# A model tower with routed experts on one core: the last segment loads through two queues into four buffer sets, and its chunk table is turned by TensorE

**Profile.** How to read it: one execution, slowest core, us unless ns; L and a number is a source line. 1 busy time by engine, 2 the same in 40 slices (tenths; PEclk the granted TensorE clock), 3 DMA queues, 4 the chain that set the end, 5 groups by cost and what they waited for, 6 DMA issues and landing times.

```text
span 2801.0 us, 32525 instructions
## 1 busy us (share of the span) xinstructions
PE 2494.4 (89%) x9824; PEld 1547.7 (55%) x9824; DVE 1803.6 (64%) x4526; ACT 1583.0 (57%) x2677; POOL 451.3 (16%) x469
## 2 busy tenths in 40 slices
PE   4899999999999999999999989999999998995211
PEld 3456656655666565565665656666666665653111
DVE  4367666666776666676767667777777866765211
ACT  2466666666666666666666646666666665653000
POOL 2101002000100200200200211131142131113222
PEclk9899999999999999999999999999999999996555
DMA  9300000000000000000000121121111102111211
GB/s 201 58 0 16 8 9 19 9 9 10 9 7 8 14 6 9 15 6 9 15 6 9 13 55 36 49 47 36 31 43 38 28 12 50 35 28 44 56 43 31
DMA packets 139490, 78.79 MB, mean 28 GB/s; under 512 B 21860, under 2 KB 134379, under 8 KB 139318
## 3 DMA queue, kind: packets, MB, share of 16 engines
q1 hardware_dynamic: 125366, 60.17, 9.2%
q0 software_dynamic: 13952, 16.54, 3.4%
HBM read 47.35 MB, written 41.62 MB: 32 GB/s over the span
## 4 chain that ended last, share of the span: by engine, by line
PE 85%; SPq 5%; DVE 4%; issue 2%; DMA 2%; ACT 2%; POOL 0%; POOLq 0%; DVEq 0%; ACTq 0%
PE bank L656 29%; PE bank L741 15%; PE bank L709 9%; PE bank L777 5%; PE bank L758 4%; PE bank L703 4%; PE bank L695 4%; PE bank L691 4%; PE bank L786 3%; PE bank L871 2%; PE bank L808 1%; PE bank L809 1%; DMA bin<-in_eb 1%; PE bank L797 1%; PE bank L764 1%
## 5 line engine op out<-in xcount | busy, mean ns | idle before, releaser
L741 PE MATMUL bank<-hid,w2s 128*128 128x512 f32 x1024 | 486.1, 594 | 0.0
L918 ACT ACTIVATE hid<-bank,zb 128x512 f32<-128x512 f32 x512 | 338.6, 684 | 121.7 <-PE bank L656 117.7
L1639 POOL DMA_INDIRECT slot_rows<-row,slot x128 | 129.1, 1009 | 1405.9 <-DVE slot L1447 1222.9
L709 PE MATMUL bank<-sq,mean_all 128*128 128x512 f32 x576 | 303.7, 609 | 18.9 <-ACT sq L932 18.6
L1660 POOL DMA_INDIRECT out_rows<-yo,idp x176 | 179.4, 1019 | 810.2 <-DVE yo L1574 666.0
L937 ACT ACTIVATE rs<-bank,eps_tower 128x512 f32<-128x512 f32 x256 | 175.9, 687 | 168.9 <-PE bank L709 168.3
L741 PEld LDWEIGHTS bank<-hid,w2s 128*128 128x128 f32 x1024 | 191.6, 189 | 143.5 <-issue 110.1
L656 PE MATMUL bank<-x_hi,up_hi 128*128 128x512 f32 x512 | 258.6, 505 | 10.8 <-DVE x_hi L1250 9.9
L932 ACT ACTIVATE sq<-bank,zdown 128x512 f32<-128x512 f32 x128 | 87.9, 687 | 244.8 <-PE bank L741 244.7
L656 PE MATMUL bank<-x_hi,up_lo 128*128 128x512 f32 x512 | 217.9, 426 | 0.0
L656 PE MATMUL bank<-x_lo,up_hi 128*128 128x512 f32 x512 | 206.6, 404 | 0.0
(11 more groups left out here) (291 smaller groups left out, 5320.0 us busy)
## 6 DMA issues: line engine op xcount, KB each, us to landing
slot_rows<-void_row SPq DMA_DIRECT2D x16, 792.0 KB, 13.4
xin<-slot_rows SPq DMA_DIRECT2D x176, 66.0 KB
win<-in_ew SPq DMA_DIRECT2D x176, 64.0 KB
bin<-in_eb SPq DMA_DIRECT2D x176, 64.0 KB
out_rows<-plain SPq DMA_DIRECT2D x32, 256.0 KB, 3.1
out_rows<-yo,idp POOLq DMA_INDIRECT x176
rows<-in_emb,idx POOLq DMA_INDIRECT x132, 3.5
slot_rows<-row,slot POOLq DMA_INDIRECT x128, 2.3
```

What stands on the lines that cost most here:

```text
L709: pe.matmul(b[:], mean_all[:], sq[s][:], start=True, stop=True).then_inc(s_var[s], 1)
L741: mm = pe.matmul(z[:], w2s[:, l, j, :], hid[s][:, j, :], start=False, stop=j == FB - 1)
L918: act.activation(hid[s][:, j, :], bank(s, f"up{j}", l)[:], ACT.Relu, bias=zb1[:, l, j:j + 1]) \
L1639: pool.indirect_dma_start(slots_dram, bass.IndirectOffsetOnAxis(ap=slot[s][:, q:q + 1], axis=0), row[s][:, q, :], None, bounds_check=E * S ...
```

**Old kernel.**

- time, median of 3: 2799.07 us (2798.16 to 2801.61)
- profiled execution: 2802.76 us, its span 2801.0 us
- PE busy: 2494.4 us (89%)
- DVE busy: 1803.6 us (64%)
- ACT busy: 1583.0 us (57%)
- POOL busy: 451.3 us (16%)
- chain that ended last: PE 85%, SPq 5%, DVE 4%, issue 2%, DMA 2%, ACT 2%

**Reference program.**

```python
# tokens: 128 sequences of 128, 16384 rows of D = 128
h = tower(x, ...)                       # 4 layers: linear attention, layer norm, FFN 128-512-128
h = h + gla(layernorm(h), ...)          # gated linear attention
# switch layer on f = layernorm(h), E = 16 experts
probs = softmax(f @ switch_w.T + switch_b)
routes, p = argmax(probs), max(probs)
pos  = running count of the row within its expert - 1
keep = pos < capacity                   # int(1.2 * 16384 / 16) = 1228
buf[routes, pos] = f
y    = einsum('ecd,efd->ecf', buf, expert_w) + expert_b
out  = h + where(keep, y[routes, pos], f) * p
```

**Change tried.** The chunk table has one value per chunk, the first slot; the expert is worked out from it in a register. Weights and biases lie in one array, expert by expert, and come in one transfer. In the last segment there are four buffer sets, two of them in tiles of the stream that has ended (there weights and biases come in two transfers), ScalarE issues the loads of chunks 2 and 3 of each group and SyncE those of chunks 0 and 1, and TensorE turns the table to a row that VectorE copies. The first two segments keep two sets, SyncE's queue and the table by way of DRAM.

```diff
-        table_dram = nc.dram_tensor("chunk_table", (P, 2), I32, kind="Internal").ap()
+        table_dram = nc.dram_tensor("chunk_table", (P, 1), I32, kind="Internal").ap()
...
+        SLOT = [n % 2 for n in range(BEGIN[-1])] + [g % 4 for g in range(GROUPS[-1])]
+        PREV = [max([m for m in range(n) if SLOT[m] == SLOT[n]], default=None) for n in range(len(SLOT))]
+        USES = [SLOT[:n + 1].count(SLOT[n]) for n in range(len(SLOT))]
...
+        def in_place(w, shape):
+            n = shape[0] * shape[1]
+            return w[:, 0:n].rearrange("p (a b) -> p a b", b=shape[1])
+
+        free = STREAMS - 1
+        assert LAST <= free
+        flat = hid[free][:].rearrange("p j f -> p (j f)")
+        xin = [a[:] for a in pair("xin", [P, PART, ROW])] + [in_place(flat[:, i * 1024:(i + 1) * 1024], (PART, ROW))
+                                                             for i in range(2)]
+        wb = [a[:] for a in pair("wb", [P, PART, 2 * D])] + [None, None]
+        yo = [a[:] for a in pair("yo", [P, PART, D])] + [in_place(a, (PART, D)) for a in (V[free], sq[free])]
+        idp = [sbuf(f"idp{i}", [P, PART], U32) for i in range(4)]
+
+        def weights(i, c):
+            if i < 2:
+                return wb[i][:, c, 0:D]
+            return (x[free], rs[free])[i - 2][:, c * D:(c + 1) * D]
+
+        def biases(i, c):
+            if i < 2:
+                return wb[i][:, c, D:2 * D]
+            return (cx[free], hT[free])[i - 2][:, c * D:(c + 1) * D]
...
-        expert_no = sbuf("expert_no", [P, E])
...
+        table_f = sbuf("table_f", [P, 1])
+        table_row = sbuf("table_row", [1, P], I32)
...
+        def load_chunk(eng, n, g, c):
+            j, i = g * PART + c, SLOT[n]
+            row = eng.value_load(table_row[0:1, j:j + 1], min_val=0, max_val=E * SLOTS)
+            eng.dma_start(xin[i][:, c, :], slots_dram[bass.ds(row, P), :]).then_inc(f_in[i], 16)
+            if i < 2:
+                eng.dma_start(wb[i][:, c, :], ewb[bass.ds(row // SLOTS, 1), :, :, :].rearrange("a p h d -> (a p) (h d)")) \
+                    .then_inc(f_in[i], 16)
+            else:
+                for dst, h in ((weights(i, c), 0), (biases(i, c), 1)):
+                    eng.dma_start(dst, ewb[bass.ds(row // SLOTS, 1), :, h, :].rearrange("a p d -> (a p) d")) \
+                        .then_inc(f_in[i], 16)
...
             def load_chunks(k, g):
-                if g == 0:
+                if g == 0 and k < len(SEGMENTS) - 1:
                     chunk_table(k)
+                elif g == 0:
+                    for s in range(STREAMS):
+                        sp.wait_ge(row_out[s], 16 * SEQS * (ROUNDS if s < LAST else ROUNDS - 1))
+                    sp.wait_ge(table_row_done, 1)
                 n = BEGIN[k] + g
-                if n >= 2:
-                    sp.wait_ge(f_o, n - 1)
-                for c in range(PART):
-                    j = 2 * (g * PART + c)
-                    row = sp.value_load(table_row[0:1, j:j + 1], min_val=0, max_val=E * SLOTS)
-                    e = sp.value_load(table_row[0:1, j + 1:j + 2], min_val=0, max_val=E - 1)
-                    sp.dma_start(xin[n % 2][:, c, :], slots_dram[bass.ds(row, P), :]).then_inc(f_in[n % 2], 16)
-                    sp.dma_start(win[n % 2][:, c, :], ew[:, bass.ds(e, 1), :].rearrange("p a d -> p (a d)")) \
-                        .then_inc(f_in[n % 2], 16)
-                    sp.dma_start(bin_[n % 2][:, c, :], eb[bass.ds(e, 1), :].to_broadcast([P, D])) \
-                        .then_inc(f_in[n % 2], 16)
+                if PREV[n] is not None:
+                    sp.wait_ge(f_o, PREV[n] + 1)
+                for c in range(PART if k < len(SEGMENTS) - 1 else PART // 2):
+                    load_chunk(sp, n, g, c)
...
+                if part == 1 and g == 0 and k == len(SEGMENTS) - 1:
+                    row = psum.hold_for_chunks(pe, 7, table_row_done, 1)
+                    pe.wait_ge(seg_done, k + 1)
+                    pe.matmul(row[0:1, 0:P], table_f[:], ident[:], start=True, stop=True).then_inc(table_pe, 1)
...
-                        mm = pe.matmul(b[:, c * D:(c + 1) * D], xfT[:, c * P:(c + 1) * P], win[n % 2][:, c, :],
+                        mm = pe.matmul(b[:, c * D:(c + 1) * D], xfT[:, c * P:(c + 1) * P], weights(SLOT[n], c),
                                        start=True, stop=True)
...
+                if at is None and g == 0:
+                    for s in range(STREAMS):
+                        act.wait_ge(row_out[s], 16 * SEQS * (ROUNDS if s < LAST else ROUNDS - 1))
+                    act.wait_ge(table_row_done, 1)
+                    for h in range(3):
+                        load_half(n + h, h)
                 act.wait_ge(f_tr, n + 1)
                 if n:
                     act.wait_ge(f_y, n)
                 act.activation(xfT[:], banks[CHUNK_BANK[n][0]][:], ACT.Copy).then_inc(f_xT, 1)
+                if at is None and g + 3 < GROUPS[k]:
+                    load_half(n + 3, g + 3)
+
+            def load_half(n, g):
+                if PREV[n] is not None:
+                    act.wait_ge(f_o, PREV[n] + 1)
+                for c in range(PART // 2, PART):
+                    load_chunk(act, n, g, c)
...
-                dve.tensor_tensor(lo_[:], expert_no[:], mine[:], ALU.mult).then_inc(seg, 1)
...
+                if k == len(SEGMENTS) - 1:
+                    dve.tensor_scalar(table_f[:], found[:, 3:4], float(E * SLOTS), None, ALU.min).then_inc(seg_done, 1)
+                else:
+                    if k:
+                        dve.wait_ge(table_out, 16 * k)
+                    dve.tensor_scalar(table[:], found[:, 3:4], float(E * SLOTS), None, ALU.min).then_inc(seg_done, 1)
...
+                    if g == 0 and at is None:
+                        dve.wait_ge(table_pe, 1)
+                        dve.tensor_copy(table_row[:], banks[7][0:1, 0:P]).then_inc(table_row_done, 1)
+                    dve.wait_ge(f_in[i], (32 if i < 2 else 48) * PART * USES[n])
...
+    w = a["L0_ffn_expert_w"].transpose(0, 2, 1)
+    experts = np.zeros((E + 1, D, 2, D), w.dtype)
+    experts[:E, :, 0, :] = w
+    experts[:E, :, 1, :] = a["L0_ffn_expert_b"][:, None, :]
```

More of the change, by code:

```diff
@@ L217, in take_turns, with build @@
                 chunk(part, k, g, None)
-def build(nc, tok, emb, pos, wq, wk, wv, wo, w1, w2, vec, gq, gk, gv, gg, gk1_t, gk2, gb, go, go_t, sw, sb, ew, eb, out):
+def build(nc, tok, emb, pos, wq, wk, wv, wo, w1, w2, vec, gq, gk, gv, gg, gk1_t, gk2, gb, go, go_t, sw, sb, ewb, out):
     VOCAB = emb.shape[0]
@@ L428, in build @@
         plain_out = each("plain_out")
-        f_in = [sem("f_in0"), sem("f_in1")]
+        f_in = [sem(f"f_in{i}") for i in range(4)]
         f_xf = sem("f_xf")
@@ L440, in build @@
         table_in = sem("table_in")
-        f_out = [sem("f_out0"), sem("f_out1")]
+        table_pe = sem("table_pe")
+        table_row_done = sem("table_row_done")
+        f_out = [sem(f"f_out{i}") for i in range(4)]
         pool_step = sem("pool_step")
@@ L488, in build @@
         found = sbuf("found", [P, 4])
-        table = sbuf("table", [P, 2], I32)
-        table_row = sbuf("table_row", [1, 2 * P], I32)
+        table = sbuf("table", [P, 1], I32)
+        table_f = sbuf("table_f", [P, 1])
+        table_row = sbuf("table_row", [1, P], I32)
         NG_ACT = 12
@@ L496, in build @@
         R_SLOT = 9
-        SEG = 24
+        SEG = 22
         WLOADS = 29
@@ L610, in _ @@
                         load_chunks(k, g)
-            for b in range(2):
-                sp.wait_ge(f_out[b], 16 * PART * (sum(GROUPS) // 2 + (sum(GROUPS) % 2 if b == 0 else 0)))
+            for i in range(4):
+                sp.wait_ge(f_out[i], 16 * PART * SLOT.count(i))
         @block.tensor
@@ L1106, in _ @@
             dve.tensor_scalar(chunk_row[:], token_no[:, 0:1], float(P), None, ALU.mult)
-            dve.tensor_scalar(expert_no[:], rank[:, 0, :], -1.0, float(E), ALU.mult, ALU.add)
             dve.tensor_scalar(expert_row[:], rank[:, 0, :], -float(SLOTS), float(E * SLOTS), ALU.mult, ALU.add)
@@ L1488, in segment_end @@
                 dve.tensor_tensor(key[:], key[:], mine[:], ALU.mult).then_inc(seg, 1)
-                dve.tensor_tensor(lo_[:], expert_no[:], mine[:], ALU.mult).then_inc(seg, 1)
                 after(16)
                 dve.tensor_reduce(found[:, 0:1], key[:], AX_X, ALU.add).then_inc(seg, 1)
-                after(17)
-                dve.tensor_reduce(found[:, 2:3], lo_[:], AX_X, ALU.add).then_inc(seg, 1)
                 dve.tensor_scalar(found[:, 1:2], found[:, 1:2], -2.0 * E * SLOTS, 2.0 * E * SLOTS, ALU.mult, ALU.add) \
                     .then_inc(seg, 1)
-                after(18)
+                after(17)
                 dve.tensor_tensor(found[:, 3:4], found[:, 0:1], chunk_row[:], ALU.add).then_inc(seg, 1)
-                after(21)
+                after(19)
                 dve.tensor_tensor(found[:, 3:4], found[:, 3:4], found[:, 1:2], ALU.add).then_inc(seg, 1)
```

(40 more changed lines are left out.)

**Forecast.** TensorE bounds the kernel to about 2520 us, loading and its issue the tail behind; the last normalising moves from 2776 to 2669 us, 25 us behind it stay, so 107 us off 2799 gives 2692 us, range 2677 to 2715.

**Effect.** Run time went down by 4.3%.

The kernel with the change took 2679.15 us (median of 4 runs, 2677.35 to 2682.86) against 2799.08 us before it: a ratio of 0.9572, 95% interval 0.9555 to 0.9588, so 119.9 us less. The profiled execution has a span of 2675.3 us; before it was 2801.0 us.

A forecast was written before the change was run, and what follows sets the result against it.

The forecast's parts named there:

- The reading of the tail: Behind about 2520 us: a tail set by loading and its issue, load and compute alternating at 18.3 to 18.7 us a group.
- two queues and four buffer sets hide the loading: Last segment: each queue issues two chunks, 3.2 to 4.2 us a group, four buffers run ahead, so loading hides.
- The estimates of issue: Queue time per chunk: from 2.64 us to 1.6 us with two transfers and 2.1 us with three.
- the main part should stay, as its PE is never short of work: Before 2520 us: the kernel is TensorE's there, so its time should not change.
- the table's round trip: Start of the last segment: the table's way, 8.5 us through DRAM, becomes about 1 us.
- The 8 us for the cheaper woven issue: Segment two's last two groups, issued by SyncE alone, give back about 8 us.
- The three half groups that ScalarE issues ahead of its first eviction: Start of the last segment: these early issues cost some 4 us again.
- 6.0 us per group: Last segment: the group period taken once loading hides; six such steps put the last normalising at 2669 us.
- the cycle of VectorE and TensorE: Last segment: normalise, transpose, multiply and add, about 5.6 us a group, to which the period falls.
- 25 us follow the last normalising: End of the kernel: the 25 us behind the last group's normalising stay as before.
- their 5.2 us: Last segment: GpSimd's four scatters need 5.2 us a group, under the 5.6 us cycle.
- The way to the other side: First two segments' 35 groups: division or later transfers hold VectorE over 3 us each, some 2806 us; slower 0.03.

**Why the prediction was right, and where its steps were not.**

The forecast was 2692 us with a range of 2677 to 2715 us; the time is 2679.15 us, in the range and near its fast end. The reading of the tail (the nine groups of the last segment, behind all tiles) held, three terms did not. That the sum came near is in part luck, since a gain that did not come was made up by one that was not in the sum.

**Main cause: loading no longer alternates with computing.** Before, a group of the tail cost 18.3 to 18.8 us, of which VectorE waited 13.0 to 13.5 us for data. The forecast had two queues and four buffer sets hide the loading, and they do: with the cheaper issue alone, on one queue and two buffer sets, the kernel took 2744.5 us; with two queues but two sets 2721.9 us; with four sets but one queue 2703.7 us; with all of it 2679.15 us. Of the 119.9 us, 55 are the cheaper issue (one register load and two transfers per chunk instead of two and three) and 65 are the queue and the buffers, with about 1 us at most for the table that TensorE turns instead of a trip through DRAM. Where a group's buffer must first come free, its issue and landing come on top of the computing: with two queues and two sets a group still cost 11.0 to 11.7 us. The Trainium skill, "DMA: Bandwidth & Descriptors", section "Anatomy of one DMA — SWDGE (gpsimd) path", says that a semaphore wait of a DMA happens on the issuing sequencer before dispatch; by that rule the wait for a buffer stops a whole queue. The trace before agrees for SyncE's queue: it issued no transfer from 2755.3 to 2764.3 us, until 1.3 us after VectorE had finished the group that held the buffer (2763.0 us). With two sets VectorE waited 5.7 to 6.5 us per group for data, with four, from the third group on, not at all.

**The estimates of issue held.** The forecast took 1.6 us per chunk with two transfers and 2.1 us with three; the trace has 1.65 and 2.18 us. Adding one register load to a chunk of three transfers brought 2.75 us, so such a load costs 0.57 us. The Trainium skill, same page, section "Latency and other measured facts", gives about 600 ns as the floor of a tensor load; the 0.57 us for a register load from the table row is close to it.

**Failed step: "the main part should stay, as its PE is never short of work".** It became 11.7 us shorter up to the last tile. In two places TensorE was short of work: when the first two segments, whose groups are woven into the rounds of tiles, begin their chunks, VectorE, whose order is fixed, stood 11.5 and 8.7 us for the first group's data, and TensorE behind it 10.6 and 7.7 us. After the change VectorE stands 6.8 and 5.9 us there, TensorE 5.9 and 4.9 us. The timeline of before, then of after, at the first group of each woven segment, with TensorE's line for the second place:

```profile
1622.18 1.11 DVE L1560 TENSOR_SCALAR xfn<-xin 128x128 f32<-128x128 f32 x4 [11.53 <-DMA bin<-in_eb]
...
2328.89 1.11 DVE L1560 TENSOR_SCALAR xfn<-xin 128x128 f32<-128x128 f32 x4 [8.66 <-DMA bin<-in_eb]
...
2330.15 1.08 PE L865 MATMUL bank<-ident,xfn 128*128 128x128 f32 x4 [7.72 <-DVE xfn L1560]
```

```profile
1616.76 1.11 DVE L1612 TENSOR_SCALAR xfn<-xin 128x128 f32<-128x128 f32 x4 [6.79 <-DMA wb<-in_ewb]
...
2319.46 1.11 DVE L1612 TENSOR_SCALAR xfn<-xin 128x128 f32<-128x128 f32 x4 [5.85 <-DMA wb<-in_ewb]
...
2320.72 0.69 PE L904 MATMUL bank<-ident,xfn 128*128 128x128 f32 x4 [4.92 <-DVE xfn L1612]
```

With the old issue put back in the woven segments alone the last tile's mark (ScalarE's work on its plain rows) stood at 2581.05 us (2568.9 with the change, 2580.6 before), and the kernel took 2697.3 us. By the marks of the tiles the lead grows from 0.7 to 6.6 us across the first of these places (1589.4 to 1683.0 us of before), to 10.4 us across the second and to 11.7 us in the last tile. The first two steps, 5.9 and 3.8 us, are larger than the 4.7 and 2.8 us by which VectorE waits less. The granted clock may be the rest: in the 6 us behind each stall it was 0.53 and 0.54 before, 0.71 and 0.72 after; no run separates the two. From 70 to 2520 us TensorE was busy 98% on average (2390.5 of 2450 us), and this mean hid both stalls. The finer slices of the page before did not: behind the start of the kernel, the only two slices of its PE row at 8 ahead of the tail, the 24th and the 34th, are these places (from 1611 and from 2311 us).

**Failed term: the table's round trip, "8.5 us becomes about 1 us".** The turn itself (TensorE makes the table a row, VectorE copies it) takes under 3 us, but it stands in TensorE's and VectorE's order behind their last woven group and begins 7 us after SyncE has issued its last woven load (2595.0 us), so the first load still comes at 2604.5 us. With the table sent through DRAM again the kernel took 2679.8 us, and the first load came 36.6 us after the last tile's mark instead of 35.6 us. The 8 us for the cheaper woven issue at that place were right: in that run SyncE was free to send the table 7.9 us earlier than before (26.6 us after the last tile's mark instead of 34.5 us). What filled the gap was left out of the sum: each queue has only half of the first group to issue, so from the first load to the first normalising it is 5.5 us instead of 11.9 us. These 6.4 us stand in for the 7.5 us that the table did not bring; that is luck. The three half groups that ScalarE issues ahead of its first eviction were put at 4 us ahead of the first normalising; they hold ScalarE behind it, and for 2.5 us (the transposes end at 2612.3 us, the eviction starts at 2614.8 us).

**Mis-sized term: 6.0 us per group.** The two steps from the first group's normalising to the third's took 8.8 us, as forecast; the six steps from there to the last took 26.7 us, 4.5 us each and not 6.0. The forecast took 5.6 us for the cycle of VectorE and TensorE from a group before the change and rounded up; that group's lines give 5.3 us (from the normalising at 2683.69 us to the end of the addition at 2688.98; the 4.2 us after which it had the buffer free are the start of that addition). Part of the 4.5 us is the clock of that execution: in the run with the table through DRAM, at a granted clock of 0.50, a step took 5.2 us, and the time was the same. For VectorE does not set the end: the forecast let 25 us follow the last normalising, and it is 29.8 us, since GpSimd's 36 scatters of 1.29 us, 5.2 us a group, run from 2619.9 to 2666.5 us without catching up. With half of them left out the time was 2670.0 us. The tail after the change is the scatters'; the forecast had named their 5.2 us but put them below the cycle.

**The sum.** By the traces the span fell by 125.7 us where 107 were forecast: 11.7 us of the rest lie before the last tile, 2.2 us between it and the first normalising (13.7 us gained, 11.5 forecast), and 4.7 us behind that (65.3 us left, 70 forecast: 9.5 us less up to the last normalising, 4.8 us more behind it). The medians, 119.9 us apart, leave 13 us of the same.

**The way to the other side** was that the division for the expert, or later transfers, would hold VectorE in the woven groups. Neither shows: a chunk with the division in 1.65 us is 0.99 us cheaper than before, and VectorE's waits at the start of the woven groups became shorter. With two register loads, three transfers and the division a chunk took 2.75 us, without the division before the change 2.64 us, so the division may cost some 0.1 us.

**What to carry to other kernels.**

Where a loader waits for a buffer that the consumer frees late, a group cost issue plus landing plus computing here; cheaper issue shortens it, but only buffers that let the loader run ahead remove the sum, and then the next engine in line (here the scatters) is the bound to work out. Look for single long waits at the places where a kind of work begins, even where the bottleneck engine is 98% busy on average; a slice a tenth below its neighbours can be one. A shortcut between engines is worth only the time between its own start in program order and the old path's end.

**What the runs showed of the hardware that was not expected.**

TensorE's clock rose in the tail of the profiled execution after the change, and no gain shows from it. Stretches of that run (stretch, length, busy us of PE, PEld, DVE, ACT and POOL with instructions, granted clock, DMA share, GB/s):

```profile
2612.00:2620.00 8.00, 3.15 (x14) 2.53 (x12) 5.61 (x24) 1.20 (x2) 0.11 (x1) 0.62 0.74 201
2620.00:2630.00 10.00, 5.13 (x32) 4.74 (x33) 7.61 (x30) 1.19 (x2) 7.87 (x8) 0.75 0.79 222
2630.00:2640.00 10.00, 4.38 (x30) 3.65 (x28) 7.25 (x29) 1.20 (x2) 7.56 (x9) 0.84 0.65 173
```

And the run with the table through DRAM:

```profile
2620.00:2630.00 10.00, 5.19 (x24) 4.66 (x24) 6.54 (x26) 1.20 (x2) 5.39 (x6) 0.50 0.65 184
```

At a granted clock of 0.50 (the level of 1.2 GHz) a group takes VectorE and TensorE 5.2 us; in the stretches in which 2.4 GHz was granted for part of the time, groups came down to 3.9 us (normalising at 2618.8 and at 2622.7 us). From 2640 us the first run is back at 0.50; the run with the table through DRAM stays at 0.50 up to 2650 us and has 0.62 in the 10 us behind. Why the one rose earlier is open: from 2612 to 2620 us TensorE was busy 3.15 of 8 us in the one and 3.25 us in the other. From the first load to the last scatter both runs need the same 61 us, since GpSimd sets it. From 2612 to 2630 us all transfers of the core together moved 201 to 222 GB/s, four times what the tail moved before (54 GB/s from 2600 to 2700 us), at a DMA share of 0.74 to 0.79: even then the DMA engines were free for a fifth to a quarter of the time.
